# Rotary of an attention: the half-swapped projection on TensorE replaced by products across the row halves on VectorE

**Profiler page.** One profiled execution on the slowest core, in us unless ns is written; L12 is line 12 of the kernel. 1 busy time (PEld: TensorE's weight loads), 2 busy tenths in 40 slices (PEclk: granted clock), 3 DMA queues, 4 the chain that ended last, 5 costly groups with the idle time before them and its releaser, 6 DMA issues.

```text
span 1146.9 us, 28596 instructions
## 1 busy us (share of the span) xinstructions
PE 970.4 (85%) x9014; PEld 837.8 (73%) x9014; DVE 747.5 (65%) x2773; ACT 607.3 (53%) x1505; POOL 696.5 (61%) x767
## 2 busy tenths in 40 slices
PE   4888888877987799999999947699788898999991
PEld 3566666655775799999999935476566678989991
DVE  4578888876874577876566646477877645433563
ACT  2566666644332355655554535556565446756660
POOL 1105777767777675006777677777776567765542
PEclk9899999988996899999999968868877667999996
DMA  8444523511256677657777653334222113332434
GB/s 209 102 93 122 141 65 101 156 59 47 81 153 190 187 216 213 171 167 210 201 215 212 192 154 107 84 91 103 61 63 62 42 45 91 93 89 78 138 91 129
DMA packets 228053, 144.06 MB, mean 126 GB/s; under 512 B 55059, under 2 KB 213187, under 8 KB 227907
## 3 DMA queue, kind: packets, MB, share of 16 engines
q1 hardware_dynamic: 151618, 65.37, 21.4%
q0 software_dynamic: 20992, 43.30, 12.7%
q10 hardware_dynamic: 55296, 33.56, 10.1%
HBM read 78.76 MB, written 64.49 MB: 125 GB/s over the span
## 4 chain that ended last, share of the span: by engine, by line
PE 52%; DVE 15%; POOL 13%; issue 8%; SPq 5%; DMA 3%; ACT 3%; DVEq 0%; POOLq 0%; ACTq 0%
PE bank L834 9%; PE bank L860 6%; PE bank L909 4%; PE bank L919 4%; PE bank L630 4%; PE bank L643 4%; PE bank L811 3%; PE bank L845 3%; POOL expert_rows L1824 3%; PE bank L604 3%; POOL late_more L1817 2%; DVE x L1714 2%; PE bank L680 2%; SPq L487 2%; POOL xn2T L1817 2%
## 5 line engine op out<-in xcount | busy, mean ns | idle before, releaser
L1798 POOL DMA_INDIRECT expert_rows<-xn2T,slot x256 | 251.8, 984 | 95.3 <-issue 72.1
L1817 POOL DMA_INDIRECT xn2T<-expert_results,slot x128 | 123.2, 963 | 103.3 <-DMA expert_results<-arena 65.1
L834 PE MATMUL bank<-wexp,arena 128*128 x768 | 142.3, 329 | 3.6 <-issue 2.0
L990 ACT ACTIVATE work<-bank 128x512 f32<-128x512 f32 x128 | 76.6, 599 | 91.5 <-PE bank L630 91.0
L834 PEld LDWEIGHTS bank<-wexp,arena 128*128 128x128 f32 x768 | 117.9, 194 | 9.8 <-issue 7.9
L1583 DVE TENSOR_TENSOR arena<-arena,bank 128x176 f32<-128x176 f32 x224 | 69.3, 333 | 84.5 <-ACT arena L1096 78.8
L1104 ACT ACTIVATE arena<-bank 128x512 f32<-128x512 f32 x96 | 57.3, 597 | 118.3 <-DMA expert_results<-arena 79.3
L1138 ACT ACTIVATE arena<-bank,wcopy 128x128 f32<-128x128 f32 x320 | 90.8, 370 | 54.5 <-PE bank L909 54.5
L1834 POOL DMA_INDIRECT expert_results<-yb,back x80 | 79.8, 997 | 59.1 <-DVE yb L1736 36.2
L860 PE MATMUL bank<-wexp,arena 88*128 x768 | 108.2, 286 | 4.6 <-ACT arena L1104 4.0
L630 PE MATMUL bank<-cst,work 128*128 128x128 f32 x512 | 94.9, 315 | 19.5 <-DVE arena L1257 11.9
(11 more groups left out here) (211 smaller groups left out, 2103.4 us busy)
## 6 DMA issues: line engine op xcount, KB each, us to landing
arena<-expert_rows SPq DMA_DIRECT2D x384, 64.0 KB
expert_results<-arena ACTq DMA_DIRECT2D x96, 256.0 KB
expert_rows<-zero SPq DMA_DIRECT2D x130, 64.0 KB
arena<-in_ctxT ACTq DMA_DIRECT2D x32, 256.0 KB
xg<-expert_rows SPq DMA_DIRECT2D x80, 68.0 KB
expert_rows<-xn2T,slot POOLq DMA_INDIRECT x320
wx<-in_mix SPq DMA_DIRECT2D x16, 256.0 KB
late_rows<-expert_results SPq DMA_DIRECT2D x8, 512.0 KB
```

The source lines that it names most:

```text
L834: mm = pe.matmul(out[:, b * 2 * I0:(b + 1) * 2 * I0], xgT[:, n % 2, 2 * h + b, :], wflat[:, bass.ds(offsets[m][2 * h + b], 2 * I0)], start ...
L990: act.activation(work2[:, u % 2, :], (w0, w3, w3, w3)[u][:, :], ACT.Copy).then_inc(S["pt_copied"], 1)
L1798: pool.indirect_dma_start(xs, bass.IndirectOffsetOnAxis(ap=slot[:, t, k:k + 1], axis=0), xn2all[:, t, :].bitcast(I32), None).then_inc(s_sc ...
L1817: pool.indirect_dma_start(rows[:, k, :].bitcast(I32), None, ys, bass.IndirectOffsetOnAxis(ap=slot[:, t, k:k + 1], axis=0)).then_inc(ready, 16)
```

**Starting point.**

| | us |
|---|---|
| time, median of 3 (lowest, highest) | 1151.75 (1149.68, 1157.3) |
| the profiled execution: time | 1148.7 |
| its span | 1146.9 |
| PE busy in the span | 970.4 |
| DVE busy | 747.5 |
| POOL busy | 696.5 |
| ACT busy | 607.3 |

**Computes.**

```python
def _rope(x):
    b, s, d = x.shape
    half = d // 2
    inv_freq = 1.0 / 10000.0 ** (jnp.arange(half, dtype=jnp.float32) / half)
    ang = jnp.arange(s, dtype=jnp.float32)[:, None] * inv_freq[None, :]
    cos, sin = (jnp.cos(ang), jnp.sin(ang))
    x1, x2 = (x[..., :half], x[..., half:])
    return jnp.concatenate([x1 * cos - x2 * sin, x1 * sin + x2 * cos], axis=-1)
...
qp = _rope(jnp.einsum('bsd,ed->bse', q, wq))
kp = _rope(jnp.einsum('bsd,ed->bse', k, wk))
vp = jnp.einsum('bsd,ed->bse', v, wv)
...   # 16 heads of 8, a band of 32 rows to each side, softmax, output projection
x = x + jnp.tanh(g_xattn[0]) * _L0_xattn_ref(_layernorm(x, axis=-1), ctx_1024, ctx_1024, ...)
x = x + jnp.tanh(g_ffn[0]) * _L0_ffn_ref(_layernorm(x, axis=-1), ...)   # 64 experts, top 8
```

**Patch.** TensorE projects with the straight weights only. VectorE makes the sine part in two operations on 64 partitions each, which read the projection and the sines of one half of the partitions and write the other half of the rope tile; then the cosine part in one operation on 128 partitions, which releases the bank; the last operation subtracts. The swapped weights are still loaded.

```diff
                     def project(n, w, rhs, done):
-                        for h in range(2 - L):
-                            mm = pe.matmul(w[:, h * GTOK:(h + 1) * GTOK], wqk[:, n, h * P:(h + 1) * P], rhs,
-                                           start=True, stop=True)
-                        mm.then_inc(done, 1)
+                        pe.matmul(w[:, 0:GTOK], wqk[:, n, 0:P], rhs, start=True, stop=True).then_inc(done, 1)
...
                     def rotate(n, ready, read, added, out):
                         dve.wait_ge(ready, F + 1)
                         for h in range(2):
-                            a = dve.tensor_tensor(rope[:, 2 * n + h, :].rearrange("p (b s) -> p b s", s=SEQ),
-                                                  w0[:, h * GTOK:(h + 1) * GTOK].rearrange("p (b s) -> p b s", s=SEQ),
-                                                  cst[:, C_COS + 64 * h:C_COS + 64 * h + 64].unsqueeze(1).to_broadcast([P, GB, 64]),
-                                                  ALU.mult)
-                        a.then_inc(read, 1)
+                            own, other = slice(64 * h, 64 * h + 64), slice(64 - 64 * h, 128 - 64 * h)
+                            dve.tensor_tensor(rope[own, 2 * n + 1, :].rearrange("p (b s) -> p b s", s=SEQ),
+                                              w0[other, 0:GTOK].rearrange("p (b s) -> p b s", s=SEQ),
+                                              cst[other, C_SIN:C_SIN + 64].unsqueeze(1).to_broadcast([64, GB, 64]), ALU.mult)
+                        dve.tensor_tensor(rope[:, 2 * n, :].rearrange("p (b s) -> p b s", s=SEQ),
+                                          w0[:, 0:GTOK].rearrange("p (b s) -> p b s", s=SEQ),
+                                          cst[:, C_COS:C_COS + 64].unsqueeze(1).to_broadcast([P, GB, 64]), ALU.mult).then_inc(read, 1)
                         dve.wait_ge(read, F + 1)
                         if n == 0 and F:
                             dve.wait_ge(S["k_masked"], F)
-                        dve.tensor_tensor(out, rope[:, 2 * n, :], rope[:, 2 * n + 1, :], ALU.add).then_inc(added, 1)
+                        dve.tensor_tensor(out, rope[:, 2 * n, :], rope[:, 2 * n + 1, :], ALU.subtract).then_inc(added, 1)
```

**Forecast.** VectorE was taken to bound the rotations' part of the first attention: 12 steps x 0.72 = 8.6 us, first four steps 0 to 1 us, TensorE's gains nothing, nothing given back later; forecast 1161 us, range 1154 to 1168.

**Outcome.** Change in run time: +3.3%.

| | before | after |
|---|---|---|
| time, median of 10 (lowest, highest), us | 1148.73 (1142.56, 1157.3) | 1186.25 (1182.9, 1192.95) |
| ratio, 95% interval | | 1.033 (1.03 to 1.036) |
| span of the profiled execution, us | 1146.9 | 1187.8 |

The change made the kernel slower by 3.3%, 37.5 us by the medians. The loss lies in the first attention. One row a kernel shows it: the last operation of the key rotation, once for each of the 16 groups (count, duration ns min/median/max, first and last start in us), before and then after.

A forecast was written before the change was run, and what follows sets the result against it.

The forecast's parts named there:

- The direction and the path: First attention, reciprocal to end of query rotation: VectorE holds the chain, so added operations there delay the kernel's end undiminished.
- The price of an operation: One more VectorE operation in each rotation, first attention: 0.34 to 0.38 us each, 0.72 us a step, all on the chain.
- The first steps: First four of 16 steps, first attention: VectorE has less to do, shorter projections may pay; 0 to 1 us.
- the change on TensorE: Halved projections in the first attention: about 0.5 us goes twice a step, where TensorE waits anyway, so counted as nothing.
- The strongest way to the other side: If TensorE's order held the first attention's 16 steps: about 1 us less each, less some of the rotations; 1142 us.

**Why the prediction was wrong.**

The main cause, with the numbers that show it: the change made VectorE's part of each step of the first attention 1.45 us longer, and TensorE, which stood 2.19 us a step for the two rotations in place of 1.40, had its clock brought down to 1.2 GHz once a step, just where the chain runs on TensorE, for another 1.46 us. With the new rotation on VectorE, the old projections on TensorE and both of TensorE's waits for the rotations filled with matmuls that nobody reads, the clock stayed at 2.4 GHz and the kernel took 1170.97 us, against 1185.59 us without the filler (1.018 and 1.034 of the kernel before): of the 37.5 us of the change some 22 are VectorE's operations and the rest, some 15, the clock. Within the first attention, 36.7 us longer from the first key rotation to the last, it is 19.4 and 17.3.

**The direction and the path were right.** The prediction said that both rotations stand in a stretch where VectorE holds the chain, and that an operation more there goes to the end of the kernel undiminished. The trace agrees: VectorE's part went from 6.72 to 8.17 us a step, and of the 37.5 us 36.7 arose in the first attention and nothing gave them back.

**The price of an operation was mis-sized.** The prediction took the added product in each rotation at 0.34 to 0.38 us, what one costs in a pair on 128 partitions, 0.72 us a step. These figures hold the overlap of the order before the change in them: a pair that stands with 0.67 us in the chain took 0.74 us, as it began before the operation ahead of it had ended. Measured, VectorE's part grew by 1.45 us, twice the 0.72. That a product on half the partitions takes as long as one on all of them was foreseen and holds (median 422 ns against 414). What was not: the operations stopped overlapping. Before, two products of 414 ns took 0.75 us together, and the first began 0.09 us before the operation ahead of it ended. With half products each operation begins only when the one ahead has ended: gaps of 0.01 us between 0.42, 0.42 and 0.44 us in the chain, and 0.04 us behind the operation ahead of the rotation. So three products cost 1.33 us in place of 0.79, and the start is some 0.13 us later as well; twice a step, that is 1.34 of the 1.45 us. The Trainium skill, VectorE: DVE Perf Modes, section "Two Vector instructions with no wait between them", has the rule: an instruction is held when an input or its output starts in another quadrant of partitions than the one last read from, or last written to, in that memory, and "A held instruction starts only when every earlier Vector instruction has finished". The traces agree: here the half products read and write at partitions 64 and 0 by turns, and the overlap of 0.09 us became a gap of 0.04.

**The first steps were mis-sized.** The prediction let 12 of the 16 steps carry the cost in full, 8.6 us, and gave the first four 0 to 1 us together. With the clock kept full the key rotations of the 16 groups spanned 19.4 us more than before. At 1.44 us a step (VectorE's part 8.16 against 6.72) the last 11 of the 15 steps between them make 15.9 us of it, and the first four some 3.5. Of what was missed on VectorE the price is the larger part: 12 steps at 1.45 us are already 17.4 us. Of the whole miss the largest part is the next step, the 17.3 us of the clock.

**The step that failed outright: the change on TensorE was counted as nothing, and with it TensorE's matmuls on the chain were taken to keep their time.** That the shorter projections gain nothing was right: with the old projections put back beside the new rotation the time was 1185.59 us, the same, and with nothing changed but that half of the projections is left out, a step at full clock took 14.18 us against 14.17. But TensorE's waits themselves were not free. Before, the granted clock was 1.00 from 50 to 220 us; after, 0.81, and the matmuls behind the query rotation took 1.09, 0.43 and 1.84 us in place of 0.63, 0.22 and 1.05. Either half of the change is enough to bring this on: with the new rotation alone TensorE stood 2.86 us a step, the clock was 0.88 and a step 17.14 us; with the shorter projections alone (the sine part is then of the wrong columns) it stood 2.15 us, the clock fell in some of the steps, a step there took 17.04 us, the first attention 19.3 us longer, and the kernel 1157.74 us, 0.9% slower although work had only been taken away. The Trainium skill, TensorE: Matmul & The Clock Gate, section "Part 1: The HAM clock gate", says that "the default state is throttled, and activity releases the throttle". The runs agree: in the kernel after the change, filling one of the two waits raised the mean clock from 0.81 to 0.89 and saved nothing; with the new rotation alone, filling both raised it from 0.88 to 1.00 and saved 14.6 us.

**The strongest way to the other side** was that TensorE's order held the steps and half of its projections saved about 1 us in each. With the shorter projections alone that would have shown; the step at full clock stayed at 14.18 us, and the kernel became slower by 0.9%.

**What stays open.** In the four kernels in which the clock fell, the step read from each, one with the low clock, took 17.04 to 17.20 us, whether VectorE's part was 6.72 or 8.17 us and whether the mean clock was 0.81 or 0.89. The effects of the two halves of the change therefore don't add up, and a little filler brought nothing. Why the step settles at this length was not tested. The kernel after the change with both waits filled was not run, so the share of the clock rests on the new rotation alone. Nor was it tested what gave back some 9 us behind the first attention with the shorter projections alone, or whether half products in another order, or on the same quadrants, would overlap again, so that the change of quadrants takes the overlap away is argued from the order of starts and not shown by a run of its own.

**What to carry to other kernels.**

An operation added on another engine, in a stretch where TensorE waits for it, costs its own time and may cost TensorE's clock as well; look at the granted clock of the stretch and at the matmuls right behind the wait, and price a step both ways. Less work on TensorE is not safe either: here it made the first attention 19.3 us longer. Operations on half the partitions took the time of whole ones here, and those that switched between the halves started without overlap: count such operations at full duration, one after the other.

**What the runs showed of the hardware that was not expected.**

- 1.0 us of matmuls in each of two waits, whose results nobody reads, made the kernel 14.6 us faster (1185.59 to 1170.97 us, 1.034 to 1.018 of the kernel before), with VectorE's part unchanged (8.17 and 8.16 us a step) and the granted clock up from 0.88 to 1.00 (50 to 220 us).
- Taking 1 us of matmuls out of a step, with VectorE's work left at its duration, made the first attention 19.3 us longer and the kernel 0.9% slower (1157.74 us); the step where the clock fell took 17.04 us in place of 14.17.
- Products on 64 partitions that move rows from one half to the other took 417 to 427 ns, against 393 to 425 ns on 128 partitions in place, and started without overlap, at intervals of 0.43 to 0.44 us.
